# Six small transformer stages on one chip: a centred query weight, other orders on five engines, and three attention bodies without filler products

## The chip, the cores and the metric

The kernel runs on the 8 cores of one Trainium2 chip. The batch of 32 sequences is split over the cores, four sequences of 64 tokens each; no core talks to another. The time is the device time of the slowest core in microseconds (us). A core has five engines with queues of their own, each working through its own program in order and waiting on semaphores: TensorE (PE, matrix products; its weight loads are PEld), VectorE (DVE), ScalarE (ACT), GpSimd (POOL) and SyncE (SP, which issues DMAs).

## The reference

`x` is 32 x 64 tokens x 128 features and goes through six residual stages, each closed by a layer norm without scale or shift. Everything is float32.

```python
x = layernorm(x + linear_attention(x))                 # A: phi(q), phi(k) = elu + 1, 16 heads of 8
x = layernorm(x + cross_attention(x, ctx, causal))     # B: q = x @ Wq + bq; keys, values from ctx; softmax
x = layernorm(x + moe(x))                              # C: 2 shared + 4 routed experts, top 2, 128 -> 512 -> 128
x = layernorm(x + causal_attention_with_rope(x))       # D
x = layernorm(x + cross_attention(x, ctx, rel_bias, key_mask))  # E
x = layernorm(x + gelu_expert(x) * router_prob)        # F: h @ W2 + b2, times the softmax of 8 router logits
```

The layer norm of a row is (y - mean) / sqrt(var + 1e-5). A query of stage B is that times `Wq`, plus `bq`; since mean and deviation belong to the row, the same value comes from y @ (Wq - column means of Wq), scaled by the row's 1/deviation, plus `bq`.

## The kernel before

A core holds N = 256 tokens as two tiles `t` of 128 tokens, each of two sequences. Tokens stand on the partitions for sums, norms and softmax, and features on the partitions (transposed by TensorE, then copied out of PSUM by ACT) wherever a product follows. No planner orders anything: each engine's block at the end of its section is its program, and what an engine does next is the next call there. The order of the calls is therefore the schedule, and an instruction that waits holds up all behind it on its engine.

A norm has a fixed path. `collect` and `variance` (DVE) make mean and variance. Then 1/sqrt comes in one of two ways: by logarithm and exponential on ACT (`deviation` in the scalar block, stages in `BY_LOG` and the last tile), or as a power on GpSimd (`deviation` in the gpsimd block, after a further DVE instruction that adds eps). `normalize` (DVE) writes `x_new`, `turn_x` (PE) transposes it, `take_xT` (ACT) copies it out, and products use it.

Stage A ends in `lin_out` (PE) and the DVE steps `lin_sums` to `lin_residual`, which write `y_A`. The context's keys and values for B and E are projected by `project_context`, and `mask_keys_B` spreads the keys over eight masked copies (three on ACT, five on DVE).

An attention stage (B, D, E) has for each tile: scores into the two PSUM halves of `ps_s` (`scores`, line 419), the row maximum (`maximum`, line 994, one DVE instruction for the 1024 scores of a row), two subtractions (`shift`, line 1008), the exponential (`exponentiate`, line 745, on ACT), the transpose of the probabilities (`turn_probs`, line 433), their copy out (`take_probsT`), the products with the values (`attend`, line 460: 32 products of 18 columns for a tile), the division, the transpose of the heads (`turn_heads`) and the output product (`project_out`, line 471). `attention_body` holds these calls in each engine's block. In the body of D, calls for E are woven in (`following`): its seeds, its queries by `project` and `take_q`, its scores.

`keep_busy(bank, n)` (line 304) issues n products of the constant zero column `nothing` with 512 columns in bf16. Nothing reads them. They stand ahead of the first products (seven), behind the state products (three), and at ten further calls in B, D and E and around them.

Stages C and F take four hidden blocks for tile 0 (`first_tile`) while the norm of tile 1 is still under way, then those of tile 1; C goes on with 20 further blocks for both tiles at once (`hidden`, line 561, and `output`, line 577), the longest stretch of the kernel. The router logits are `gate` (line 538, with the bias at 537). In F they go through `router_shift`, `exponentiate_gate` (GpSimd, line 1210) and `router_weight`; `feed_forward_F` then adds b2 and the residual (line 1089), multiplies, and closes with the norm for tile 0 and then tile 1.

## Time and profile before

| | |
|---|---|
| median of 3 runs | 95.57 us (95.54 to 96.92) |
| profiled execution | 94.96 us, slowest core's span 93.0 us (core 2) |
| spans of the 8 cores | 92.0 to 93.0 us, granted clock 0.976 to 0.994 |
| busy on the slowest core | PE 80.1 us, PEld 58.7, DVE 51.6, ACT 48.2, POOL 22.6 |
| DMA | 6.73 MB, over by 28 us |

Times in the trace are us from the start of the span. Whatever lies between span and time (94.96 less 93.0) is start and end of the launch. The busy time of an engine is a mean over stages: what a stage is bound by is read from the chain of work that ended last and from the timeline, where an instruction's note in brackets says how long its engine had been idle and which instruction released it. Stages by time on the slowest core: A to 12, B 12 to 27, C 27 to 51, D 51 to 67, E 67 to 81, F and the last norm 81 to 91.

### The profile page before, as it was taken

What the parts mean: (1) busy time and instruction counts of PE and PEld (TensorE: products, weight loads), DVE (VectorE), ACT (ScalarE), POOL (GpSimd) and SP (SyncE); (2) the same over time, 40 slices, a digit from 0 to 9 for tenths busy, and PEclk for the clock granted to TensorE, in tenths of its full rate; (3) what the DMA queues carried; (4) which work ended last, traced back from release to release, by engine and by line L of the source; (5) the groups of instructions that cost most, each with busy time, mean ns of one, the idle gap of its engine ahead of it and who ended that gap; (6) DMA issues with size and microseconds to landing.
All of it is one profiled execution on the core that took longest, in us unless ns stands there. A gap on an engine that the chain in (4) does not pass through costs nothing.

```text
span 93.0 us, 1862 instructions; the slowest of 8 cores (92.0 to 93.0 us)
## 1 busy us (share of the span) xinstructions
PE 80.1 (86%) x691; PEld 58.7 (63%) x691; DVE 51.6 (56%) x162; ACT 48.2 (52%) x126; POOL 22.6 (24%) x30
## 2 busy tenths in 40 slices
PE   6998997999998999999999999899893999998300
PEld 2694553368676899999999683288521578667200
DVE  0206897997721159420224485988659487445660
ACT  4024087297264575645541658688553498255620
POOL 7411065000007920000000047970000001066500
PEclk9999999999999999999999999999999999999955
DMA  2699999999960000000000000000000000000000
GB/s 58 134 242 292 253 276 309 328 315 275 171 163 0 0 0 4 0 0 0 7 0 0 0 0 0 0 7 0 0 0 0 0 7 0 0 0 0 0 28 28
DMA packets 3049, 6.73 MB, mean 72 GB/s; under 512 B 353, under 2 KB 1633, under 8 KB 3042
## 3 DMA queue, kind: packets, MB, share of 16 engines
q1 hardware_dynamic: 2754, 6.44, 25.7%
q10 hardware_dynamic: 288, 0.20, 0.7%
q8 instruction: 5, 0.08, 0.4%
q14 instruction: 2, 0.02, 0.1%
HBM read 6.50 MB, written 0.13 MB: 71 GB/s over the span
## 4 chain that ended last, share of the span: by engine, by line
PE 67%; DVE 16%; ACT 7%; issue 4%; POOL 2%; POOLq 1%; ACTq 0%
PE ps_s L561 9%; PE ps_s L577 6%; PE ps_m L460 6%; DVE row_max L994 5%; PE ps_s L419 5%; PE ps_s L304 5%; PE ps_m L577 4%; PE ps_t L577 3%; PE ps_t L433 3%; DVE shifted L1008 3%; ACT probs L745 3%; PE ps_s L552 3%; PE ps_m L471 2%; POOL g_exp L1210 2%; DVE heads L924 2%
## 5 line engine op out<-in xcount | busy, mean ns | idle before, releaser
L784 ACT ACTIVATE shifted<-ps_s,pc 128x256 f32<-128x256 f32 (+1 forms) x36 | 14.5, 426 | 11.5 <-PE ps_s L561 8.0
L561 PE MATMUL ps_s<-xT,w_ff 128*128 128x256 f32 x40 | 11.9, 380 | 0.0
L994 DVE TENSOR_REDUCE row_max<-ps_s 128x16 f32<-128x1024 f32 x6 | 7.3, 1220 | 3.3 <-PE ps_s L419 3.3
L1193 POOL TENSOR_TENSOR rstd<-var_eps,minus_half 128x1 f32<-128x1 f32 x5 | 3.0, 596 | 23.1 <-DVE var_eps L937 23.1
L577 PE MATMUL ps_s<-w_ff,shifted 128*128 128x128 f32 x48 | 8.1, 280 | 0.1
L577 PEld LDWEIGHTS ps_s<-w_ff,shifted 128*128 128x128 f32 x48 | 7.4, 191 | 1.1 <-ACT shifted L784 0.5
L1008 DVE TENSOR_TENSOR shifted<-ps_s,row_max 128x512 f32<-128x512 f32 x12 | 7.7, 685 | 0.2
L1244 POOL TENSOR_TENSOR rel_keys<-rel,key_neg 128x1024 f32<-128x1024 f32 x2 | 4.7, 2350 | 12.5 <-DMA rel<-in_rel_table 12.5
L1235 POOL TENSOR_TENSOR k_heads_D<-qkT,pa 128x512 f32<-128x512 f32 x2 | 2.1, 1049 | 22.2 <-DVE qkT L989 22.2
L745 ACT ACTIVATE probs<-shifted 128x512 f32<-128x512 f32 x9 | 5.6, 631 | 3.6 <-DVE shifted L1008 3.6
L419 PE MATMUL ps_s<-k_heads_B,qT 64*64 64x512 f32 x32 | 4.8, 610 | 2.1 <-ACT qT L731 1.5
L433 PE MATMUL ps_t<-pa,probs 128*128 128x128 f32 x36 | 5.7, 281 | 0.6 <-ACT probs L745 0.4
L561 PEld LDWEIGHTS ps_s<-xT,w_ff 128*128 128x128 f32 x40 | 6.1, 192 | 0.0
L433 PEld LDWEIGHTS ps_t<-pa,probs 128*128 128x128 f32 x36 | 4.0, 140 | 2.9 <-ACT probs L745 2.5
L552 PE MATMUL ps_s<-xT,w_ff 128*128 128x128 f32 x32 | 5.4, 291 | 0.4 <-issue 0.4
L304 PE MATMUL ps_s<-nothing 128*128 128x512 bf16 x12 | 4.8, 527 | 0.9 <-POOL nothing L1248 0.9
L714 ACT ACTIVATE log_var<-mean_var,eps 128x1 f32<-128x1 f32 x7 | 2.0, 293 | 6.2 <-DVE mean_var L933 3.8
L577 PEld LDWEIGHTS ps_m<-w_ff,shifted 128*128 128x128 f32 x32 | 4.8, 191 | 0.4
L577 PE MATMUL ps_m<-w_ff,shifted 128*128 128x128 f32 x32 | 4.9, 274 | 0.0
L552 PEld LDWEIGHTS ps_s<-xT,w_ff 128*128 128x128 f32 x32 | 4.2, 191 | 1.0 <-issue 0.6
L577 PE MATMUL ps_t<-w_ff,shifted 128*128 128x128 f32 x32 | 4.6, 283 | 0.1
L1104 DVE SCALAR_TENSOR_TENSOR y_C<-ps_m,g_weights,y_C 128x128 f32<-128x128 f32 x4 | 1.2, 348 | 5.9 <-PE ps_m L577 5.9
(185 smaller groups left out, 168.2 us busy)
## 6 DMA issues: line engine op xcount, KB each, us to landing
w_ff<-in_w_experts SPq DMA_DIRECT2D x7, 512.0 KB, 11.0
pc<-in_pack_c SPq DMA_DIRECT2D x1, 605.0 KB, 8.7
rel<-in_rel_table SPq DMA_DIRECT2D x2, 256.0 KB, 16.4
b<-in_b_rows SPq DMA_DIRECT2D x1, 448.0 KB, 16.3
pb<-in_pack_b SPq DMA_DIRECT2D x1, 289.5 KB, 5.0
pa<-in_pack_a SPq DMA_DIRECT2D x1, 204.5 KB, 3.4
pb<-in_pack_b SPq DMA_DIRECT2D x1, 128.5 KB, 3.5
xT<-in_xT SPq DMA_DIRECT2D x1, 128.0 KB, 2.6
```

Source lines behind the costliest of these rows:

```text
L304: pe.matmul(bank_[:], nothing[:].broadcast_to([P, P]), nothing[:].broadcast_to([P, 512]), start=True, stop=True)
L419: mm = pe.matmul(ps_s[t][half][batch(b), :], q[rows_, batch(b)], k_heads[lay.name][rows_, t * BT + b, :, :], start=False, stop=True, skip_ ...
L433: mm = pe.transpose(ps_t[half][:, i * P:(i + 1) * P], probs[:, t, first:first + 2, :], ident)
L460: mm = pe.matmul(ps_m[t][batch(b), i * 2 * HV:(i + 1) * 2 * HV], probsT[:, t, i, batch(b)], v_heads[lay.name][:, t * BT + b, i, :], start= ...
L552: pe.matmul(h_bank[j % 3][:, tok(t)], w1(expert(f, 0), j), xT[:, 1 + 3 * f, tok(t)], start=True, stop=True).then_inc(s_mm1, 1)
L561: pe.matmul(h_bank[j % 3][:, 0:N], w1(e, j % FB), xT[:, 1 + 3 * f, :], start=True, stop=True)\
L577: pe.matmul(acc_bank[group][t][:, t * D:(t + 1) * D], h[:, (f * C_BLOCKS + j) % RING, tok(t)], w2(e, j % FB), start=first and (t == 0 or g ...
L745: act.activation(probs[:, t, some, :], shifted[:, t, some, :], ACT.Exp, scale=HD**-0.5 if lay is not LAYER_E else 1.0).then_inc(s_exp, 1)
L784: act.activation(h[:, k % RING, some], h_bank[j % 3][:, some], ACT.Relu if f == 0 else ACT.Gelu, bias=W("C_b1" if f == 0 else "F_b1")[:, j ...
L994: dve.tensor_reduce(row_max[:, t, :], ps_s_tile[t][:].rearrange("p (h k) -> p h k", k=S), AX.X, ALU.max)\
L1008: dve.tensor_tensor(shifted[:, t, some, :], ps_s[t][half][:].rearrange("p (h k) -> p h k", k=S), row_max[:, t, some].unsqueeze(2).broadcas ...
L1244: pool.tensor_tensor(rel_keys[:, t, :, :], rel[:], key_neg[:, t, :].unsqueeze(1).broadcast_to([P, H, S]), ALU.add)\
```

## The change

It is one program against another with five kinds of edit.

Queries of B: `centre_query_weight` makes Wq less its column means once, as two products into one PSUM region. `turn_y` transposes y_A itself, `project_rows` multiplies it with the centred weight, `scale_rows` (DVE) multiplies by 1/deviation, `turn_rows` transposes, `take_q` adds the bias. x_new of stage A is still made, later, for the residual. The norm of stage A moves from the power on GpSimd to the logarithm on ACT.

Context: keys and values are separate calls, keys of B ahead of `lin_out`, keys and values of E between the scores of B's two tiles; two of the eight masked copies of B's keys are made on GpSimd, four on ACT, two on DVE. ACT takes E's keys and values between its copies of xT(0,0) and xT(0,1).

Norms: `BY_LOG` and `BY_POWER` list each tile of each stage; tile 1 of stages B and C goes to GpSimd. Behind C, the statistics of tile 0 stand ahead of the last sum of tile 1. In F both statistics come ahead of both `normalize` calls.

Orders and parts: gate(0, 0) moves into `first_tile`, `turn_x` of tile 1 moves ahead of the last output there, D's rotated products are interleaved by tile and its first scores stand ahead of its value products, `take_q` of E's tile 1 moves ahead of the body's exponentials on ACT, `router_shift(0)` moves behind the statistics of tile 1, b2 of F is written into the accumulator by `open_last` and the DVE instruction that added it goes.

Filler: within the attention bodies, the calls ahead of and between `turn_probs` and `attend` go for tile 0 (four products in B, five in D, two in E); those that wait for the heads of tile 1 stay, less one in E. Outside the bodies, three before `lin_out` become one, and the ones before B's first `turn_x`, between D's `turn_x` calls and behind `first_tile` go.

```diff
--- before.py
+++ after.py
...
-BY_LOG = (1, 2, 3)
-LAST = (5, 1)
+BY_LOG = ((0, 0), (0, 1), (1, 0), (2, 0), (3, 0), (3, 1), (5, 1))
+BY_POWER = ((1, 1), (2, 1), (4, 0), (4, 1), (5, 0))
...
-KEYS_B_ACT, KEYS_B_DVE = range(0, 3), range(3, 8)
+KEYS_B_POOL, KEYS_B_ACT, KEYS_B_DVE = range(0, 2), range(2, 6), range(6, 8)
...
+            def centre_query_weight():
+                pe.wait_ge(s_pb, 16)
+                pe.wait_ge(s_minus_mean, 1)
+                pe.wait_ge(s_state, 1)
+                pe.matmul(ps_s[0][0][:, 0:P], ident, W("B_wq"), start=True, stop=False)
+                pe.matmul(ps_s[0][0][:, 0:P], minus_mean[:], W("B_wq"), start=False, stop=True)\
+                    .then_inc(s_centred_mm, 1)
+            def turn_y(t):
+                pe.wait_ge(s_y_A, t + 1)
+                pe.transpose(ps_t[0][:, tok(t)], y_A[:, t, :], ident).then_inc(s_yT_mm, 1)
+            def project_rows(t):
+                pe.wait_ge(s_yT, t + 1)
+                pe.wait_ge(s_centred, 1)
+                pe.matmul(ps_m[t][:, 0:P], yT[:, t, :], wq_centred[:], start=True, stop=True).then_inc(s_q_mm, 1)
+            def turn_rows(t):
+                pe.wait_ge(s_q_rows, t + 1)
+                pe.transpose(ps_m[t][:, P:2 * P], q_rows[:, t, :], ident).then_inc(s_proj, 1)
             def turn_x(n, t):
                 pe.wait_ge(s_x, normed(n, t))
+                if n == 0:
+                    pe.wait_ge(s_q, t + 1)
                 pe.transpose(turned_x(n, t), x_new[:, n, t, :], ident).then_inc(s_xT_mm, 1)
...
+                if lay is LAYER_B:
+                    pe.wait_ge(s_xT, t + 1)
...
                 n = lay.norm + 1
-                if lay is not LAYER_E:
-                    keep_busy(ps_m[0], 2 if lay is LAYER_B else 3)
                 turn_probs(lay, 0, 0)
-                keep_busy(ps_m[1], 1)
                 turn_probs(lay, 0, 1)
-                keep_busy(ps_m[1], 1)
                 attend(lay, 0, 0)
                 attend(lay, 0, 1)
                 turn_probs(lay, 1, 0)
@@ -501,7 +540,9 @@
                               start=True, stop=True).then_inc(s_marked, 1)
                     keep_busy(ps_t[0], 1)
                 else:
-                    keep_busy(ps_t[0], 2)
+                    keep_busy(ps_t[0], 2 if lay is LAYER_B else 1)
+                if lay is LAYER_E:
+                    open_last(0)
                 turn_heads(lay, 1)
...
                     if lay is LAYER_E:
-                        keep_busy(ps_s[1][1], 1)
-                    turn_x(n, 1)
-                    if lay is LAYER_E:
                         gate(1, 1)
...
+            def open_last(t):
+                pe.wait_ge(s_b2_in, 16)
+                pe.matmul(acc_bank[NE][t][:, t * D:(t + 1) * D], ones, b2[:, NS + NE, :], start=True, stop=False,
+                          skip_group_check=True)
...
                 for j in range(3):
                     hidden_half(f, j, 0)
+                if f == 0:
+                    gate(0, 0)
                 output(f, 0, 0)
                 hidden_half(f, 3, 0)
                 for j in range(1, HALF_BLOCKS):
+                    if j == HALF_BLOCKS - 1:
+                        if f == 1:
+                            open_last(1)
+                        turn_x(1 + 3 * f, 1)
                     output(f, j, 0)
...
-                    for t in range(T):
-                        gate(0, t)
+                    gate(0, 1)
...
                 lin_state(t)
-            keep_busy(ps_s[1][1], 3)
+            project_context_keys("B")
+            keep_busy(ps_s[1][1], 1)
             for t in range(T):
                 lin_out(t)
-            project_context(0, "B")
-            project_context(1, "E")
+            centre_query_weight()
+            project_context_values("B")
+            turn_y(0)
             pe.wait_ge(s_const, 1)
+            pe.wait_ge(s_centred, 1)
             masks(LAYER_B, 0)
-            keep_busy(ps_t[0], 1)
-            turn_x(0, 0)
-            project(LAYER_B, 0)
-            turn_x(0, 1)
+            project_rows(0)
+            turn_y(1)
+            turn_rows(0)
+            project_rows(1)
             scores(LAYER_B, 0, 0)
             scores(LAYER_B, 0, 1)
-            project(LAYER_B, 1)
+            project_context_keys("E")
+            turn_rows(1)
+            project_context_values("E")
+            for t in range(T):
+                turn_x(0, t)
             pe.wait_ge(s_vB, 1)
...
-            for t in range(T):
-                open_rotated(t)
+            open_rotated(0, 0)
+            open_rotated(0, 1)
+            open_rotated(1, 0)
             turn_x(2, 0)
-            keep_busy(ps_s[0][0], 1)
+            open_rotated(1, 1)
+            project_rotated(0, 0)
             turn_x(2, 1)
-            for t in range(T):
-                project_rotated(t)
+            project_rotated(0, 1)
+            project_rotated(1, 0)
+            project_rotated(1, 1)
             masks(LAYER_D, 0)
+            for half in range(HALVES):
+                scores(LAYER_D, 0, half)
             for t in range(T):
                 project_values(t)
-            for t in range(T):
-                if t:
-                    pe.wait_ge(s_rope_mul, 2 * T)
-                    masks(LAYER_D, t)
-                for half in range(HALVES):
-                    scores(LAYER_D, t, half)
+            pe.wait_ge(s_rope_mul, 2 * T)
+            masks(LAYER_D, 1)
+            for half in range(HALVES):
+                scores(LAYER_D, 1, half)
...
                 exponentiate(lay, 0, 0)
-                if lay is LAYER_E:
-                    take_q(LAYER_E, 1)
                 exponentiate(lay, 0, 1)
                 take_probsT(lay, 0, 0)
...
-                if lay is not LAYER_E:
+                if following:
                     deviation(lay.norm + 1, 1)
                 if not following:
                     activate(lay is LAYER_E, 3, t=0)
                 take_xT(lay.norm + 1, 1)
+                if following:
+                    take_q(following, 1)
...
-            take_context()
+            take_context_B()
+            mask_keys_B(KEYS_B_ACT[0:3])
+            take_centred()
+            take_yT(0)
+            deviation(0, 0)
+            mask_keys_B(KEYS_B_ACT[3:])
+            take_yT(1)
+            deviation(0, 1)
+            take_q(LAYER_B, 0)
+            take_q(LAYER_B, 1)
             take_xT(0, 0)
-            take_q(LAYER_B, 0)
+            take_context_E()
             take_xT(0, 1)
-            take_context_E()
-            take_q(LAYER_B, 1)
             attention_body(LAYER_B)
             feed_forward(0)
-            for t in range(T):
-                deviation(2, t)
+            deviation(2, 0)
             take_xT(2, 0)
...
+            def scale_rows(t):
+                dve.wait_ge(s_q_mm, t + 1)
+                dve.wait_ge(s_rstd_log, BY_LOG.index((0, t)) + 1)
+                dve.tensor_scalar(q_rows[:, t, :], ps_m[t][:, 0:P], rstd[:, t, :], None, ALU.mult).then_inc(s_q_rows, 1)
...
                     seed(1, 0)
-                if lay is LAYER_E:
-                    router_shift(0)
                 dve.wait_ge(s_y, lay.tile(1))
                 collect(n, 1, y_sum[1])
                 variance(n, 1)
+                if lay is LAYER_E:
+                    router_shift(0)
                 normalize(n, 1, y_sum[1])
...
-                dve.wait_ge(s_gate, first + 3)
-                dve.scalar_tensor_tensor(y_F[:, t, :], b2[:, NS + NE, :], g_probs[:, t, NR - 1:NR],
-                                         x_new[:, 4, t, :], ALU.mult, ALU.add).then_inc(s_sum_F[t], 1)
...
                         add_sum_C(t, SHARED_SUM + e, acc_bank[1 + e][t][:, t * D:(t + 1) * D], g_weights[:, t, e:e + 1])
+                        if e == NE - 1:
+                            dve.wait_ge(s_sum_C[t], SUMS)
+                            collect(2, t, y_C[:, t, :])
+                            if t == 0:
+                                variance(2, 0)
+                normalize(2, 0, y_C[:, 0, :])
+                variance(2, 1)
+                normalize(2, 1, y_C[:, 1, :])
...
-                    dve.wait_ge(s_sum_F[t], 1)
+                    dve.wait_ge(s_gate, GATE_STEPS + 2 * T + 3 * (t + 1))
                     dve.wait_ge(s_mm2[t], C_BLOCKS + F_BLOCKS)
                     dve.scalar_tensor_tensor(y_F[:, t, :], acc_bank[NE][t][:, t * D:(t + 1) * D],
-                                             g_probs[:, t, NR - 1:NR], y_F[:, t, :], ALU.mult, ALU.add)\
-                        .then_inc(s_sum_F[t], 1)
-                    dve.wait_ge(s_sum_F[t], 2)
+                                             g_probs[:, t, NR - 1:NR], x_new[:, 4, t, :], ALU.mult, ALU.add)\
+                        .then_inc(s_sum_F, 1)
+                    dve.wait_ge(s_sum_F, t + 1)
                     collect(5, t, y_F[:, t, :])
                     variance(5, t)
+                for t in range(T):
                     normalize(5, t, y_F[:, t, :])
...
-            lin_divide(1)
             dve.wait_ge(s_y_A, 1)
             collect(0, 0, y_A[:, 0, :])
+            variance(0, 0)
+            lin_divide(1)
             lin_residual(1)
-            variance(0, 0)
+            scale_rows(0)
             dve.wait_ge(s_y_A, 2)
             collect(0, 1, y_A[:, 1, :])
             variance(0, 1)
-            mask_keys_B(KEYS_B_DVE[0:1])
-            normalize(0, 0, y_A[:, 0, :])
-            mask_keys_B(KEYS_B_DVE[1:2])
-            normalize(0, 1, y_A[:, 1, :])
-            mask_keys_B(KEYS_B_DVE[2:])
+            mask_keys_B(KEYS_B_DVE)
+            scale_rows(1)
+            for t in range(T):
+                normalize(0, t, y_A[:, t, :])
             take_values_B()
             attention_body(LAYER_B)
...
-                pool.wait_ge(s_var, (n if n == 0 else n - len(BY_LOG)) * T + t + 1)
-                pool.tensor_tensor(rstd[:, t, :], var_eps[:, t, :], minus_half[:], ALU.pow).then_inc(s_rstd, 1)
+                pool.wait_ge(s_var, BY_POWER.index((n, t)) + 1)
+                pool.tensor_tensor(rstd[:, t, :], var_eps[:, t, :], minus_half[:], ALU.pow).then_inc(s_rstd_power, 1)
...
                 pool.tensor_copy(id16[:], ident)
+                pool.wait_ge(s_kT, 1)
+                mask_keys("B", slice(KEYS_B_POOL.start, KEYS_B_POOL.stop))
                 pool.wait_ge(s_pb, 16)
                 pool.tensor_copy(causal[:], W("causal")).then_inc(s_const, 1)
-                for t in range(T):
-                    deviation(0, t)
                 pool.wait_ge(s_mask_in, 16 * BT)
...
             add_output_bias(LAYER_B)
+            deviation(1, 1)
             add_key_mask()
+            deviation(2, 1)
             for t in range(T):
```

## Rows read from the trace of the kernel before

**Rows 1.** The page, part 4: the chain that ended last, share by engine.
```profile
PE 67%; DVE 16%; ACT 7%; issue 4%; POOL 2%; POOLq 1%; ACTq 0%
```

**Rows 2.** Windows, core 2: stretch, busy us (x count) by engine, granted clock, DMA.
```profile
33.00:36.00 3.00, 3.00 (x22) 2.79 (x21) 2.46 (x13) 2.13 (x6) 0.07 (x1) 1.00 0.01 3
61.50:65.50 4.00, 3.90 (x77) 3.51 (x77) 2.88 (x8) 3.44 (x9) 0.60 (x1) 1.00 0.02 4
70.70:72.10 1.40, 0.00 (x0) 0.00 (x0) 1.22 (x2) 0.74 (x3) 0.00 (x0) 1.00 0.00 0
```

**Rows 3.** Chain of waits in order of time, three pieces: start us, us, what.
```profile
0.88 3.17 PE ps_s L304 x7
...
31.20 0.22 PE ps_m L538 x2
...
60.63 0.21 PE ps_m L304
```

**Rows 4.** Timeline, end of stage A to B's first exponentials (start, us, engine, line).
```profile
11.05 0.29 DVE L915 TENSOR_TENSOR y_A<-heads,x_in 128x128 f32<-128x128 f32 x1
...
11.63 0.70 PE L352 MATMUL ps_s<-ctxT,pb 128*128 128x256 f32 x2
...
12.26 0.69 PE L355 MATMUL ps_s<-pb,ctxT 128*64 128x64 f32 x16
...
12.32 1.30 ACT L691 ACTIVATE k_heads_B<-kT_B,pa 128x256 f32<-128x256 f32 x3
...
13.85 0.27 ACT L724 COPY xT<-ps_m 128x128 f32<-128x128 f32 x1 [0.23 <-PE ps_m L361]
...
14.69 0.37 ACT L729 ACTIVATE qT<-ps_m,pb 128x128 f32<-128x128 f32 x1 [0.58 <-PE ps_m L376]
...
14.95 0.84 DVE L975 COPY v_heads_B<-ps_s 64x256 f32<-64x256 f32 x2
...
15.10 0.79 ACT L681 COPY v_heads_E<-ps_s 64x256 f32<-64x256 f32 x2
...
15.92 0.37 ACT L699 COPY kT_E<-ps_s 128x256 f32<-128x256 f32 x1
...
16.41 1.22 DVE L994 TENSOR_REDUCE row_max<-ps_s 128x16 f32<-128x1024 f32 x1 [0.62 <-PE ps_s L419]
...
18.39 1.23 ACT L745 ACTIVATE probs<-shifted 128x512 f32<-128x512 f32 x2 [1.20 <-DVE shifted L1008]
```

**Rows 5.** Timeline, the norm of B's tile 1 and the hidden blocks that follow.
```profile
28.40 0.41 DVE L958 TENSOR_SCALAR x_new<-ps_m,mean_var,rstd 128x128 f32<-128x128 f32 x1 [1.17 <-ACT rstd L719]
...
29.67 1.41 PE L552 MATMUL ps_s<-xT,w_ff 128*128 128x128 f32 x8 [0.40 <-issue]
```

**Rows 6.** Timeline, end of C to D's first scores.
```profile
50.47 0.35 DVE L1104 SCALAR_TENSOR_TENSOR y_C<-ps_t,g_weights,y_C 128x128 f32<-128x128 f32 x1 [0.32 <-PE ps_t L577]
...
51.95 0.77 DVE L958 TENSOR_SCALAR x_new<-y_C,mean_var,rstd 128x128 f32<-128x128 f32 x2 [0.52 <-ACT rstd L719]
...
56.06 1.09 PE L419 MATMUL ps_s<-k_heads_D,qkT 64*64 64x512 f32 x8
```

**Rows 7.** Timeline, the queries and scores of E's tile 1.
```profile
69.95 0.49 PE L376 MATMUL ps_m<-xT,pc 128*128 128x128 f32 x2
...
71.89 0.25 ACT L731 COPY qT<-ps_m 128x128 f32<-128x128 f32 x1
...
72.19 1.19 PE L419 MATMUL ps_s<-k_heads_B,qT 64*64 64x512 f32 x8 [1.54 <-ACT qT L731]
```

**Rows 8.** Timeline, norms by power, router and last norms of F.
```profile
82.12 0.56 POOL L1193 TENSOR_TENSOR rstd<-var_eps,minus_half 128x1 f32<-128x1 f32 x1 [2.90 <-DVE var_eps L937]
...
85.07 1.65 POOL L1210 TENSOR_TENSOR g_exp<-base_e,g_shifted 128x8 f32<-128x8 f32 x1 [0.78 <-DVE g_sum L1082]
...
87.69 0.35 DVE L958 TENSOR_SCALAR x_new<-y_F,mean_var,rstd 128x128 f32<-128x128 f32 x1 [0.67 <-POOL rstd L1193]
...
90.53 0.34 DVE L958 TENSOR_SCALAR x_new<-y_F,mean_var,rstd 128x128 f32<-128x128 f32 x1 [0.66 <-ACT rstd L719]
```

126 lines of the change are left out of this document (64 added, 62 removed).

## The prediction

> **What bounds the kernel now.** I read the page's chain first: two thirds of the span are TensorE, a sixth VectorE [rows 1]. Then the windows: in stage C TensorE never rests [rows 2], so that whatever moves C's start moves its end by the same. Then the timeline around each place that the diff touches, where the bracket of a row tells who let the engine go. The reader should see there that the attention bodies and the norms are chains through four engines, and that several links wait only because an engine has another call first. ACT takes E's second queries at 71.89 though their product had started at 69.95 [rows 7], and TensorE stands still for 1.4 us before its scores [rows 2]. The power on GpSimd releases the norm of F's tile 0, and DVE does nothing for tile 1 until that is done [rows 8].
>
> **The change part by part.** Negative is time won.
>
> *Front, B's queries.* Today the product for tile 0 waits for the whole norm, and qT starts at 14.69 [rows 4]. The new chain starts from y_A(0), ready at 11.34 [rows 4]: but PE comes to `turn_y(0)` only when the centred weight (0.44) and B's values (0.7) are through, near 11.8. Copy (0.27) to 12.3, product (about 0.5) to 12.9, scaling to 13.3, transpose to 13.65. There take_q(0) could start, but on ACT deviation(0,1) is ahead, and its mean comes from statistics that DVE makes behind scale_rows(0): mean near 13.7, Ln and Exp to 14.25. So qT near 14.2: won, 0.5. The masked keys: ACT's three take 1.30 for 3 [rows 4], GpSimd's two end near 11.1, the DVE's two near 14.4. None is later than qT(0).
>
> *What stands behind it.* DVE now has two normalizations and take_values_B (0.84 [rows 4]) between qT and the first maximum, which comes near 16.2, not 16.41 [rows 4]: 0.2 left of the 0.5. Then ACT: between take_q(1) and the first exponential stand xT(0,0) (0.27), E's keys (0.37), E's values (0.79) and xT(0,1) (0.27) [rows 4], and the first can't start before PE has done E's keys, turn_rows(1), E's values (a full pair takes 12.26 less 11.63, plus 0.6 [rows 4]) and turn_x(0,0), near 17.5. By overlap of their starts the four take 1.45: first exponential near 18.95, against 18.39 [rows 4], though its input is ready before 18. PE's scores for tile 1 come 0.7 later too, which costs the second maximum 0.3 and is covered by ACT's delay. Sum for front and B's body: **+0.45**. Bounds: -0.5 if the exponential isn't held, the whole gain of the queries; +1.2 if the 1.70 of ACT stands in full against the 0.5.
>
> *B to C.* Tile 1's norm waits on ACT behind three activations: x_new starts at 28.40, and its ACT release was 1.17 late [rows 5]. By the power on GpSimd (0.56 [rows 8]), which is otherwise waiting, it starts 0.3 earlier; the transpose no longer stands behind the last output, so the eight hidden products come about 0.5 before 29.67 [rows 5]. gate(0,0), 4 products of which a pair is 0.22 [rows 3], leaves the path into a place where PE waited for the first activation anyway: -0.4. Together **-0.9**; bounds -1.0 and -0.5 (only the first part). C itself is all TensorE and passes it on.
>
> *C to D.* Last sum of tile 1 ends at 50.82, x_new(0) starts at 51.95 [rows 6]. With tile 0's statistics ahead, x_new(0) starts near 51.4; tile 1 now has the 0.56 power and the eps instruction and starts near 52.7, which is 0.3 late, but its rotated products then run behind tile 0's. The last product by cosines ends 0.2 later than now, yet its sum is all that the first scores wait for, because the value products (0.6) have gone behind them: scores near 55.6 against 56.06 [rows 6]. The values then delay the scores of tile 1 by 0.2, under DVE's maximum of tile 0. **-0.4**; bounds -0.6 and +0.3 (the late tile 1 decides).
>
> *Filler in the bodies.* Eleven products of 0.21 each [rows 3]. The two or three ahead of turn_probs fill a wait for the exponential: nothing. Of the two between, one is under the ACT copy; the other may hold attend by 0.1. D and E: **-0.1** together, B nothing, since ACT is late there; bounds -0.84 (two in B and in D on the chain, 4 x 0.21) and 0. The others outside are covered: -0.
>
> *E's second queries.* Product at 69.95, 0.5 later it is there, nothing ahead on ACT: qT at 70.5 instead of 71.89, scores at 70.85 instead of 72.19 [rows 7], the second maximum straight behind the shifts of tile 0. E's body was bound by just this chain: **-1.3**; bounds -1.35 and -0.9. Behind it `turn_probs` meets an exponential that is ready at 72.0.
>
> *E to F.* Statistics before router_shift(0) (-0.57 on x_new(1)), transpose ahead of the last output and no filler: the copy, gate(1,1), its shift and the power g_exp come earlier by **-0.5**; bounds -0.57 and -0.2. router_shift(0) is 0.4 later, covered by that power of tile 1 on GpSimd.
>
> *Tail.* Today x_new(0) waits till 87.69 for GpSimd and only then come five instructions for router and sum, the statistics, ACT's pair and x_new(1) at 90.53 [rows 8]: 2.84. With g_exp(1) ready at 86.2 (85.07 + 1.65 - 0.5 [rows 8]) and tile 0's statistics through at 86.4, DVE goes on at once: three router steps to 87.0, sum 87.4, statistics 87.95, ACT 88.6, x_new(1) at 88.65. That is 1.9 before 90.53, 1.4 of it new; one instruction of 0.36 has gone as well. **-1.4**; bounds -1.5 and -0.9 (GpSimd late). Its output DMA is still the last.
>
> Sum: 0.45 - 0.9 - 0.4 - 0.1 - 1.3 - 0.5 - 1.4 = **-4.2**. The profiled execution took 94.96, its span 93.0: 90.8 by it. The median of the runs, 95.57, is 0.6 above; I take the sum from the median: **91.4**.
>
> **TensorE's clock.** The fillers keep TensorE working, so the loss that could follow is the clock. The first seven took 0.45 each, double the 0.21 of later ones [rows 3]: the lower level, 1.2 of 2.4 GHz. But all of 61.5 to 65.5, a stretch of D with no filler, was granted 1.00, and so was 70.7 to 72.1 with no product at all [rows 2]. Without the eleven, such stretches grow by some 1 to 1.5 us, while the 1.4 us pause of E goes. I cost it at nothing. The Trainium skill, "TensorE: Matmul & The Clock Gate", section "Part 4: PE-mode transpose", speaks against this: transposes, it says, don't count as busy in the same way and the full clock doesn't engage for them. By that rule bodies that are mostly transposes and narrow products would fall to half rate once the fillers are gone; the trace so far disagrees, since D's stretch is mostly these.
>
> **The rivals.**
> - *The clock falls in the bodies* (slower). PE's part of the chain in a body is about 5 us; half rate for half of each adds 2.5, three times 7.5: 91.4 + 7.5 = **98.9**. It decides once 6.1 us of chain run at half rate (4.2 + 1.9 for 2%). For it: that rule, and the start at 0.45. Against: 1.00 in every window here. 0.06.
> - *B's front costs more*, with ACT's calls ahead of the exponential at +1.2, and the tail or C to D at their dear ends: -4.2 + 0.75 + 0.5 + 0.7 = -2.2: **93.3**. For it: three engines' orders must fit there. 0.17.
> - *The gains don't reach the end*: the bodies take a wait elsewhere, and E's queries give less because the maximum (DVE) follows at 1.22 for each tile [rows 4]. B to C -0.5, E -0.9, tail -0.9, front +1.2: -1.1, **94.5**, within 2%. 0.11.
> - *More than the sum*: the exponential isn't held (-0.5) and the fillers were on the chain (-0.84): -4.2 - 0.95 - 0.74 = -5.9, **89.7**; half of it is as likely. 0.12.
> - That the fillers do nothing at all is part of the forecast, not a rival.
>
> **How the numbers follow.** The forecast itself (90.5 to 92.4) has 0.54. The range of 8 in 10 takes in half of the better and most of the dearer case: 90.0 to 93.4. Two per cent, 1.9 us, is what a measurement tells from no change: faster means below 93.66. Faster 0.54 + 0.12 + 0.17 = 0.83; within 2% 0.11; slower 0.06.
>
> **What would show it.** The first exponential of B near 18.9 behind E's values on ACT; first hidden products of tile 1 0.5 nearer to those of tile 0; D's scores 5.2 us after C's last sum started, not 5.6; no stop of TensorE before E's second scores; two x_new at the end less than 1 us apart; granted clock 1.00 until TensorE's last product. Wrong would be: a granted clock below 1 inside a body, or queries in B no earlier than before.

## The result, and the profile after

| | before | after |
|---|---|---|
| median, two measurements | 96.06 us (95.54 to 96.92, 4 runs); 95.79 us (94.92 to 96.43, 10 runs) | 91.06 us (90.78 to 91.3, 4 runs); 90.81 us (90.44 to 90.91, 6 runs) |
| ratio after : before, 95% interval | | 0.948 [0.938, 0.959]; again 0.949 [0.944, 0.954] |
| profiled execution, slowest core's span | 94.96, 93.0 us | 91.13, 88.6 us |

The kernel is 5% faster; the forecast was 91.4. The medians are over all executions; the ratios leave out those that ran slow on one die as a whole or over 1.5% above the kernel's fastest, which occur with every kernel. Cores start their work 7.0 to 8.2 us into the span, as their inputs come in, so the two traces are compared by a chain that begins later: from stage A's first state product to the start of the last x_new. It is 82.50 us before and 78.05 after, and agrees within 0.06 us over the cores (core 0 after 0.2 more, in the front). The change is worth **4.45 us** of chain, where the prediction's sum says 4.2.

The page of the kernel after: busy time, TensorE's granted clock by slice, and the chain by engine.

```profile
PE 77.0 (87%) x686; PEld 57.7 (65%) x686; DVE 53.3 (60%) x159; ACT 49.3 (56%) x130; POOL 23.4 (26%) x32
...
PEclk9999999999999999999999999999999999999995
...
PE 64%; DVE 12%; ACT 9%; DMA 6%; POOL 3%; issue 3%; SPq 0%; ACTq 0%; POOLq 0%
```

Against [rows 1] VectorE has lost a quarter of its share of the chain. The clock stays up till TensorE's last product. A core's mean clock alone does not tell a fall: cores 0, 2 and 7 of the profiled kernel before have 0.976 and 0.977, yet on each all windows up to TensorE's last product (86.8 us on core 2) read 1.00, and only the idle end of the span, from 88 us on, reads 0.50. A fall that costs time shows as a lower mean together with a longer span. Windows of core 6 after, over D's body from its second transposes on and over E's queries and scores:

```profile
61.70:65.40 3.70, 3.49 (x49) 2.60 (x47) 2.71 (x9) 2.65 (x8) 0.00 (x0) 1.00 0.00 0
67.40:71.20 3.80, 3.46 (x22) 1.00 (x22) 2.96 (x5) 1.68 (x6) 0.00 (x0) 1.00 0.00 0
```

In E TensorE now works 3.46 of 3.80 us, where it had stood for 1.4 us [rows 2].

**Front and B's body.** Timeline of core 6 after, to be read against [rows 4]:

```profile
14.34 0.35 ACT L794 ACTIVATE qT<-ps_m,pb 128x128 f32<-128x128 f32 x1
...
14.75 1.19 PE L458 MATMUL ps_s<-k_heads_B,qT 64*64 64x512 f32 x8 [0.73 <-ACT qT L794]
...
16.20 1.23 DVE L1056 TENSOR_REDUCE row_max<-ps_s 128x16 f32<-128x1024 f32 x1
...
17.59 0.27 ACT L789 COPY xT<-ps_m 128x128 f32<-128x128 f32 x1 [0.51 <-PE ps_m L402]
17.75 0.38 ACT L766 COPY kT_E<-ps_t 128x256 f32<-128x256 f32 x1
...
18.01 0.79 ACT L737 COPY v_heads_E<-ps_t 64x256 f32<-64x256 f32 x2
...
18.83 0.27 ACT L789 COPY xT<-ps_m 128x128 f32<-128x128 f32 x1
18.99 1.15 ACT L810 ACTIVATE probs<-shifted 128x512 f32<-128x512 f32 x2
```

Four ACT calls stand in a row from 17.59 and the exponential follows without a gap. It has no bracket: its input was ready, and only ACT's own order held it, where before it waited for DVE.

**The norm of B's tile 1 and its hidden products** [rows 5], **and C to D** [rows 6], core 6 after:

```profile
27.86 0.36 PE L576 MATMUL ps_m<-pc,xT 128*128 128x4 f32 x2
...
28.58 0.41 DVE L1014 TENSOR_SCALAR x_new<-ps_m,mean_var,rstd 128x128 f32<-128x128 f32 x1 [0.70 <-POOL rstd L1258]
...
29.78 0.91 PE L590 MATMUL ps_s<-xT,w_ff 128*128 128x128 f32 x6
...
50.27 0.33 DVE L1163 SCALAR_TENSOR_TENSOR y_C<-ps_t,g_weights,y_C 128x128 f32<-128x128 f32 x1
...
51.02 0.35 DVE L1014 TENSOR_SCALAR x_new<-y_C,mean_var,rstd 128x128 f32<-128x128 f32 x1
...
52.31 0.35 DVE L1014 TENSOR_SCALAR x_new<-y_C,mean_var,rstd 128x128 f32<-128x128 f32 x1 [0.67 <-POOL rstd L1258]
...
55.27 1.19 PE L458 MATMUL ps_s<-k_heads_D,qkT 64*64 64x512 f32 x8 [0.28 <-DVE qkT L1051]
```

The wait for tile 1's deviation is down from 1.17 to 0.70 and released by GpSimd, and the gate of tile 0 (27.86) stands ahead of the norm. From the start of C's last sum to D's first scores it is 5.00 us instead of 5.59, though tile 1's x_new comes 1.29 behind tile 0's.

**E's second queries** [rows 7] **and the tail** [rows 8], core 6 after:

```profile
69.10 0.49 PE L417 MATMUL ps_m<-xT,pc 128*128 128x128 f32 x2
...
69.42 0.38 PE L310 MATMUL ps_t<-nothing 128*128 128x512 bf16 x1
...
69.62 0.27 ACT L796 COPY qT<-ps_m 128x128 f32<-128x128 f32 x1 [0.58 <-PE ps_m L417]
...
69.94 1.19 PE L458 MATMUL ps_s<-k_heads_B,qT 64*64 64x512 f32 x8
...
82.41 1.64 POOL L1275 TENSOR_TENSOR g_exp<-base_e,g_shifted 128x8 f32<-128x8 f32 x1 [0.86 <-DVE g_sum L1144]
...
85.54 0.32 DVE L1014 TENSOR_SCALAR x_new<-y_F,mean_var,rstd 128x128 f32<-128x128 f32 x1
...
86.28 0.35 DVE L1014 TENSOR_SCALAR x_new<-y_F,mean_var,rstd 128x128 f32<-128x128 f32 x1 [0.43 <-ACT rstd L785]
```

ACT waits for the product and takes it at once: 0.84 us from product to scores, not 2.24. At the end the two x_new are 0.74 us apart instead of 2.84.

### The profile page after: what moved, and what is told of

Read it like the earlier page. It is cut to its first block, busy times and chain, and to the rows that moved or that the text cites. A ratio compares the mean times of both kernels' runs of the same rounds, so it can differ in the third digit from the quotient of the medians.

```text
span 88.6 us, 1864 instructions; the slowest of 8 cores (87.4 to 88.6 us)
## 1 busy us (share of the span) xinstructions
PE 77.0 (87%) x686; PEld 57.7 (65%) x686; DVE 53.3 (60%) x159; ACT 49.3 (56%) x130; POOL 23.4 (26%) x32
## 4 chain that ended last, share of the span: by engine, by line
PE 64%; DVE 12%; ACT 9%; DMA 6%; POOL 3%; issue 3%; SPq 0%; ACTq 0%; POOLq 0%
PE ps_s L599 10%; PE ps_s L615 6%; PE ps_m L503 6%; DMA pa<-in_pack_a 6%; PE ps_s L458 5%; PE ps_m L615 4%; PE ps_s L590 3%; PE ps_t L615 3%; DVE row_max L1056 3%; PE ps_m L514 3%; PE ps_t L474 2%; ACT probs L810 2%; POOL g_exp L1275 2%; DVE heads L994 2%; DVE shifted L1070 2%
## 5 line engine op out<-in xcount | busy, mean ns | idle before, releaser
L310 PE MATMUL ps_s<-nothing 128*128 128x512 bf16 x8 | 3.5, 599 | 0.9 <-POOL nothing L1313 0.9
L615 PEld LDWEIGHTS ps_t<-w_ff,shifted 128*128 128x128 f32 x32 | 4.1, 191 | 0.3 <-ACT shifted L849 0.3
L829 ACT COPY probsT<-ps_t 128x512 f32<-128x512 f32 x6 | 3.4, 586 | 0.6 <-PE ps_t L474 0.4
```

The source lines that it names most:

```text
L310: pe.matmul(bank_[:], nothing[:].broadcast_to([P, P]), nothing[:].broadcast_to([P, 512]), start=True, stop=True)
L615: pe.matmul(acc_bank[group][t][:, t * D:(t + 1) * D], h[:, (f * C_BLOCKS + j) % RING, tok(t)], w2(e, j % FB), start=first and t == 0 and g ...
```

## The experiments

Twelve kernels ran, the kernel after once more among them. "Chain" is the measure above; where a core's clock fell, the chain is that of the cores that kept it. My theory was the prediction's: the gain is in the order of the calls and the body fillers matter little. The rivals were that the fillers' cost is the gain, that they protect a clock which the trace of before shows only as kept, and that single parts pay less than the sum books for them.

### The kernel after again, and with the body fillers put back

> The changed kernel itself, unedited, beside the kernels of this call. What it tells: whether its gain over before beyond the 4.4 us of the chain is the kernel before losing clock on single cores. My theory: its chain from the state products to the last norm is 78.05 us on every core, and no core of any execution has a granted clock under 0.98, while before has cores at 0.96 with 1.2 us more; median 91.0 to 91.2 us. Rival (the rest is the launch or the machine): before's cores at 0.96 do not explain its median, or the changed kernel has such cores too.

Measured 90.81 us, 0.949. In no execution of it did any core's mean clock lie below 0.986. The kernel before, in the same series, had in most executions a core at 0.958 to 0.976 with a span of 93.5 to 94.3 us beside cores of about 92.5.

```diff
                 n = lay.norm + 1
+                if lay is LAYER_B:
+                    keep_busy(ps_t[0], 2)
+                elif lay is LAYER_D:
+                    keep_busy(ps_m[0], 3)
                 turn_probs(lay, 0, 0)
+                keep_busy(ps_m[1], 1)
                 turn_probs(lay, 0, 1)
+                keep_busy(ps_m[1], 1)
```

> The changed kernel with the eleven filler products of the three bodies put back (B's first two into another PSUM bank, which is free there; the rest as before). My theory: they lie in waits for ACT and cost 0.1 to 0.2 us in D and E together, so 91.1 to 91.3 us beside the changed kernel's 91.06, and D's first attend starts at most 0.1 us later after the first exponential. Rival, fillers on the chain: two each in B, D and E at 0.21, so +1.0 to +1.3 us, 92.1 to 92.4. Rival, the clock: if the bodies without filler had lost rate, this one would be faster than the changed kernel by the loss.

Measured 91.19 us (90.96 to 91.39), 0.956 [0.951, 0.962]; chain 78.35, 0.30 more. By body: 0.13 in B, 0.12 in D, 0.06 in E. The fillers were on the path in all three, by 0.6 of a product in B and in D and 0.3 of one in E, but they are no large part of 4.45 us.

### The kernel before without the body fillers

```diff
-                if lay is not LAYER_E:
-                    keep_busy(ps_m[0], 2 if lay is LAYER_B else 3)
                 turn_probs(lay, 0, 0)
-                keep_busy(ps_m[1], 1)
                 turn_probs(lay, 0, 1)
-                keep_busy(ps_m[1], 1)
```

> The kernel before with only the eleven filler products of the bodies taken out. My theory: -0.1 to -0.3 us (about 0.998 of before), the clock stays at full rate although E's stop of 1.4 us is still there and has two fillers less behind it. Rival, fillers on the chain: -0.84 us (0.991). Rival, the clock: some windows between 60 and 80 us show a granted clock below 1.00 and the time is 2.5 us or more above before.

Measured 95.39 us (94.54 to 105.39), 0.998 [0.993, 1.003]. The chain of the cores that keep the clock is 0.27 shorter (82.23), which is what the theory said and what a ratio of 0.998 amounts to. In the profiled execution two cores fall. Windows of two cores (columns as in [rows 2]), core 5 in E and then core 7 in B:

```profile
71.00:72.00 1.00, 0.09 (x2) 0.09 (x5) 0.64 (x2) 0.93 (x3) 0.00 (x0) 0.91 0.00 0
72.00:73.00 1.00, 1.00 (x8) 0.31 (x8) 0.00 (x0) 0.39 (x1) 0.00 (x0) 0.50 0.00 0
...
20.00:21.00 1.00, 1.00 (x31) 0.92 (x28) 0.72 (x2) 1.00 (x3) 0.00 (x0) 1.00 0.97 340
21.00:22.00 1.00, 1.00 (x6) 0.83 (x7) 0.63 (x3) 0.48 (x2) 0.00 (x0) 0.54 1.06 290
```

And TensorE's timeline of core 5 there, in D and then in E:

```profile
59.80 1.19 PE L433 MATMUL ps_t<-pa,probs 128*128 128x128 f32 x8 [1.15 <-ACT probs L741]
...
71.91 2.08 PE L419 MATMUL ps_s<-k_heads_B,qT 64*64 64x512 f32 x8 [1.54 <-ACT qT L727]
```

The clock fell as TensorE came out of the 1.54 us stop ahead of E's second scores, and these took 2.08 us, not 1.19 [rows 7]. E's body lost 1.4 us by it on core 5, B's body 1.2 on core 7. These are falls inside bodies, but nothing shows that the missing fillers brought them: the kernel before has the same stop in E with all its fillers, and in the same series the span of its slowest core was 93.5 us or more in 12 of 17 executions, against 6 of 12 here. Nor does a stop alone decide. The 1.15 us ahead of D's first transposes, bare of filler, left all eight cores of this execution at 1.00, and so did the 1.54 us of E on all eight cores of the profiled kernel before.

### E's second queries: early in the kernel before, late in the kernel after

```diff
                 exponentiate(lay, 0, 0)
-                if lay is LAYER_E:
-                    take_q(LAYER_E, 1)
                 exponentiate(lay, 0, 1)
...
                 take_xT(lay.norm + 1, 1)
+                if following:
+                    take_q(following, 1)
```

> The kernel before with one edit: ACT takes E's second queries right behind their product instead of behind the first exponential. My theory: E's chain from its first scores to the last output product takes 10.8 us instead of 12.1 (-1.3), TensorE's stop is gone, and with it the cores at a granted clock of 0.96: best runs 93.3, median 93.4 to 93.8 us, so that the median falls by more than 1.3. Rival (the lost clock of single cores comes from B, not from E's stop): -1.3 us in the best run and in the median alike, cores at 0.96 stay. Rival (another wait takes its place): under 0.5 us.

Measured 93.66 us (93.47 to 95.51), 0.979 [0.974, 0.984]; chain 81.24, 1.26 less, all of it in E's body. The median fell by 2.13 us, 0.9 more than the chain: five of the six executions lie within 93.47 to 93.8, and no core at 0.96 is left in any of the six. In the sixth (95.51) one core took 2 us longer at a mean clock of 0.993.

The same edit undone in the kernel after:

> The changed kernel with that one edit undone: ACT takes E's second queries behind the first exponential again, and the bodies still have no filler. My theory (the fillers became dispensable because the stop of TensorE in E is gone): +1.3 us on the chain of every core, and on top of it single cores that fall to the lower clock in E, with a granted clock of 0.97 or less and 1.2 to 3 us more, in at least a third of the executions: median 92.9 to 94. Rival (the clock of the changed kernel does not hang on this): exactly +1.3, 92.3 to 92.5 us, and no core under 0.98.

Measured 93.67 us (92.91 to 98.0), 0.977 [0.971, 0.984], that is 2.86 us above the kernel after. Cores that kept the clock lost 1.22 in E's body (chain 79.27); cores 4, 5 and 6 lost 2.6 to 2.7. Timeline of core 5, then windows of core 5 and core 0:

```profile
70.77 2.05 PE L458 MATMUL ps_s<-k_heads_B,qT 64*64 64x512 f32 x8 [1.54 <-ACT qT L796]
```

```profile
71.00:72.00 1.00, 1.00 (x8) 0.14 (x3) 0.00 (x0) 0.25 (x1) 0.00 (x0) 0.50 0.00 0
...
71.00:72.00 1.00, 1.00 (x12) 0.42 (x5) 0.31 (x1) 0.00 (x0) 0.00 (x0) 1.00 0.00 0
```

Both cores stood for 1.54 us at the same place of the same program; one went on at 1.2 GHz, the other at 2.4. Core 7, on core 5's die, also stood for 1.54 us and stayed at 1.00. That stop is a risk for each core, and the slowest of eight sets the time. The edit of one line is worth 1.2 by order and 1.6 by the clock. Whether body fillers would lessen the risk here was not run; in the kernel before, which has them, cores fell in most executions.

### D's first scores behind its value products again

```diff
             masks(LAYER_D, 0)
-            for half in range(HALVES):
-                scores(LAYER_D, 0, half)
             for t in range(T):
                 project_values(t)
+            for half in range(HALVES):
+                scores(LAYER_D, 0, half)
```

> The kernel after with one part undone: D's first scores stand behind its value products again. Theory (the value products, 0.6 us, only moved from ahead of the scores to behind): D's opening to its first scores 5.34 + 0.3 to 0.6 us, since the rotated queries' sum is waited for anyway for a part of it; D's body gives 0.0 to 0.2 of it back; the time 0.3 to 0.5 above the kernel after. Rival (the scores wait for the rotated sum whatever stands ahead of them, and the 0.45 between the traces came from the norm's order): under 0.1, the same time.

Measured 92.24 us (92.13 to 92.34), against 95.74 of the kernel before in the same series: 1.2 to 1.4 above the kernel after, where 0.3 to 0.5 was expected. The order itself cost 0.21 of chain (0.26 before the scores, 0.04 back in the body). The rest is the clock again, this time in D: in each of the four executions one to four cores were at 0.973 to 0.975. TensorE's timeline of core 0, and its windows:

```profile
56.64 1.14 PE L458 MATMUL ps_s<-k_heads_D,qkT 64*64 64x512 f32 x8
58.99 1.20 PE L474 MATMUL ps_t<-pa,probs 128*128 128x128 f32 x8 [1.21 <-ACT probs L810]
60.32 1.58 PE L503 MATMUL ps_m<-v_heads_D,probsT 128*64 128x18 f32 x32
61.84 1.12 PE L474 MATMUL ps_t<-pa,probs 128*128 128x128 f32 x4
```

```profile
60.50:61.00 0.50, 0.50 (x20) 0.50 (x18) 0.50 (x2) 0.50 (x2) 0.50 (x1) 0.91 0.00 0
61.00:61.50 0.50, 0.50 (x12) 0.50 (x14) 0.27 (x1) 0.50 (x2) 0.07 (x1) 0.50 0.17 33
...
64.50:65.00 0.50, 0.50 (x16) 0.40 (x14) 0.29 (x1) 0.00 (x0) 0.00 (x0) 1.00 0.00 0
```

With the value products gone to the front, nothing stands between the scores of tile 1 and the first probabilities: TensorE stops for 1.21 us. The fall comes only 1.6 us behind the end of that stop, with TensorE busy in between, so it is the comparison with the kernel after, not the place, that ties the two. In the kernel after the value products stand between the two tiles' scores and the same wait is 0.59, on core 5:

```profile
59.08 1.19 PE L474 MATMUL ps_t<-pa,probs 128*128 128x128 f32 x8 [0.59 <-ACT probs L810]
```

In the kernel before three fillers stood in it. The four transposes take 1.12 us at the lower level, 0.66 at the upper, and the core loses 1.2 us up to E's first scores. The edit that I had priced for its order alone also keeps the clock in D's body, with useful work in place of filler. Why nearly the same stop in the kernel before without fillers (1.15 us) took no core of the profiled execution down is open.

### The fillers that are left

```diff
                               start=True, stop=True).then_inc(s_marked, 1)
-                    keep_busy(ps_t[0], 1)
-                else:
-                    keep_busy(ps_t[0], 2 if lay is LAYER_B else 1)
...
                     project(following, 0)
-                    keep_busy(ps_t[0], 1)
                     scores(following, 0, 0)
                     scores(following, 0, 1)
                     turn_x(n, 1)
-                    keep_busy(ps_t[0], 1)
                     project(following, 1)
-                    keep_busy(ps_t[0], 1)
...
             project_context_keys("B")
-            keep_busy(ps_s[1][1], 1)
```

> The changed kernel without any filler product but the seven at the start and the one that marks a bank as free for ACT: nine more are gone, those that wait for heads and queries of tile 1 in B, D and E and the one before the first stage's output. My theory: the clock holds through transposes and narrow products, granted 1.00 until TensorE's last product on every core, time as the changed kernel's within 0.2 us (91.0). Rival (transposes do not keep the clock): a granted clock below 1.00 in windows of the bodies and 2.5 us or more for each body that falls, 93.5 to 98.5.

The edit takes out eight products, not nine. Measured 92.17 us (90.77 to 92.59), 0.953 [0.944, 0.963]. The profiled execution has the chain of the kernel after, 78.05, and no core fell in it; the two executions without a fallen core took 90.77 and 91.05 us, as the theory said. In the four others one to three cores, on either die, were at 0.972, with spans of 89.7 to 90.2 us, and the times were 92.1 to 92.6. None of the ten executions of the kernel after has such a core. So the fillers that are left cost nothing, and the count, four of six against none of ten, speaks for their keeping the clock; but no profile caught such a fall, so neither its place nor its price is shown. The one stop over 0.5 us that only this kernel has is 0.69 us ahead of the transpose of tile 1's heads in B, where two of the eight stood. Of the eight, the four in D's woven part alone:

> The kernel after without the four single filler products that stand in D's and E's woven part, between D's last bodies and E's first scores; every other filler stays. Taking all the fillers behind the first seven away left the undisturbed chain at 78.05 us but put cores at a granted clock of 0.972 and spans of 89.7 to 90.2 in four of six executions. Theory (it is D to E, where TensorE works in short pieces between calls of ACT and DVE, that those four protect): most executions have a core at about 0.97 with a span of 89.5 to 90.2, and the median is 91.5 to 92.5. Rival (the losses come from B, the norms or the tail, whose fillers stay here): no core under 0.986, chain 78.05, time 90.8 to 91.1.

Measured 90.96 us (90.81 to 91.42), 0.954 [0.949, 0.959]; chain 78.05; no core below 0.986 in six executions. The theory missed and the rival held: these four protect nothing that these runs show. Which of the other four does (one in the front, two in B, one in E), or whether it takes several, is open.

### The gate, the norms of the tail

```diff
-                if f == 0:
-                    gate(0, 0)
                 output(f, 0, 0)
...
                 if f == 0:
-                    gate(0, 1)
+                    for t in range(T):
+                        gate(0, t)
```

> The kernel after with one part undone: gate(0, 0), four narrow products, back behind the hidden products of the second tile, beside gate(0, 1), as in the kernel before. Theory (the gate left TensorE's path for a place where TensorE waited anyway): from B's last output product to the first product of D's opening 23.27 + 0.35 to 0.46 us, so 23.6 to 23.75, and the time 0.3 to 0.45 above the kernel after, 91.2. Rival (the earlier place costs the same on TensorE, as it is not waiting there): 23.2 to 23.35 and 90.9, and the 0.46 measured between the traces has come from elsewhere.

Measured 91.25 us (91.12 to 92.4), 0.959 [0.952, 0.967]; from B's last output product to D's first opening product 23.72 us instead of 23.27: 0.45, as expected. Four products whose pair takes 0.22 in the chain [rows 3] cost the whole of their length, because C hands on every delay.

In the kernel before, both statistics of F ahead of both norms:

```diff
                     variance(5, t)
+                for t in range(T):
                     normalize(5, t, y_F[:, t, :])
```

> The kernel before with one edit: in F both normalizations stand behind both statistics, so that DVE does not wait for GpSimd's power before the router steps of tile 1. b2 is still added by DVE. My theory: from the start of the last router power to the last norm 4.2 us instead of 5.46 (-1.2 to -1.3; the remaining 0.35 of the 1.59 is the instruction that adds b2), time 94.5 us by the median. Rival (GpSimd's power of tile 0 ends the wait in any order): under 0.4 us.

Measured 93.9 us (93.81 to 95.12), 0.985 [0.977, 0.992]; the last g_exp to the last x_new 4.43 us, not 5.45. The order alone gives 1.02, less than I expected. DVE's timeline at its end:

```profile
87.58 0.35 DVE L1089 SCALAR_TENSOR_TENSOR y_F<-b,g_probs,x_new 128x128 f32<-128x128 f32 x1
...
88.78 0.31 DVE L958 TENSOR_SCALAR x_new<-y_F,mean_var,rstd 128x128 f32<-128x128 f32 x1
89.52 0.34 DVE L958 TENSOR_SCALAR x_new<-y_F,mean_var,rstd 128x128 f32<-128x128 f32 x1 [0.43 <-ACT rstd L719]
```

The sum with b2 at 87.58 is what the kernel after no longer has; with its 0.35 (0.39 from start to start) 1.4 of the 1.58 are explained. The last 0.2 no run takes apart. The median fell by 1.89 us, 0.9 more than the order gives: in three of the four executions no core is below 0.981, though the stop of 1.54 us in E stands as before. Four executions do not tell whether that is the edit or chance.

### B's first exponential, and a faster kernel

E's keys are copied by ACT while it waits between B's queries:

```diff
+            project_context_keys("E")
             scores(LAYER_B, 0, 0)
             scores(LAYER_B, 0, 1)
-            project_context_keys("E")
...
             take_q(LAYER_B, 0)
+            take_keys_E()
             take_q(LAYER_B, 1)
```

> The changed kernel with E's keys projected in TensorE's 0.7 us pause ahead of B's scores and copied by ACT in its 2 us pause behind the first queries, instead of among the four ACT calls ahead of B's first exponential. My theory (B's first exponential is held by ACT's queue, 0.56 us): it starts 0.6 to 0.8 us earlier after the first scores, and the kernel takes 0.4 to 0.6 us less than the changed one, 90.5 us. Rival (TensorE's order or DVE's maximum holds B's body, ACT only happens to be last): under 0.2 us. If the front were covered by a later wait, nothing.

Measured 90.17 us (89.7 to 90.49), 0.945 [0.940, 0.950]; chain 77.32, 0.73 less, from B's first scores to its first exponential 3.49 us instead of 4.24. Then two more calls out of the way:

```diff
                 take_probsT(lay, 0, 1)
+                if lay is LAYER_B:
+                    take_xT(0, 1)
...
             take_context_E()
-            take_xT(0, 1)
...
+            normalize(0, 0, y_A[:, 0, :])
             scale_rows(1)
-            for t in range(T):
-                normalize(0, t, y_A[:, t, :])
+            normalize(0, 1, y_A[:, 1, :])
```

> The kernel after with E's keys ahead of E's context on ACT, and two more calls taken out of the way of B's first exponential: the copy of the transposed second rows (take_xT(0, 1)) stands behind B's probability copies of tile 0, and the first normalization stands ahead of the second scaling on DVE. Theory (B's first exponential is held by ACT's order, link after link): from B's first scores to its first exponential 3.2 to 3.4 us instead of the 3.49 of the earlier keys alone and the 4.24 of the kernel after; the time 0.1 to 0.3 us below 90.17, about 90.0. Rival (with the keys moved the exponential waits for the maximum and the shift, no longer for ACT): 3.49 stays, and the time is 90.2. Second rival (the later copy holds E's first products or the hidden products behind): the gain of the body is given back by the end of B, 90.2 to 90.5.

Measured **89.97 us** (89.58 to 90.09, 7 runs), 0.943 [0.939, 0.948]; chain 77.15, first exponential 3.33 us behind the scores. Timeline of core 7:

```profile
13.99 0.36 ACT L764 COPY kT_E<-ps_t 128x256 f32<-128x256 f32 x1
...
16.51 0.27 ACT L790 COPY xT<-ps_m 128x128 f32<-128x128 f32 x1 [0.51 <-PE ps_m L401]
16.63 1.29 DVE L1073 TENSOR_TENSOR shifted<-ps_s,row_max 128x512 f32<-128x512 f32 x2
16.67 0.79 ACT L736 COPY v_heads_E<-ps_t 64x256 f32<-64x256 f32 x2
17.48 1.15 ACT L811 ACTIVATE probs<-shifted 128x512 f32<-128x512 f32 x2
```

Each of the two versions takes calls from between the second queries and the exponential, and each time the exponential moves up: 4.24, 3.49, 3.33. The exponential still has no bracket, so E's values (0.79) still stand in its way. But little is left there: the first of the two subtractions (`shifted`, 16.63 + 1.29 for both) is through near 17.3, by an estimate from that row, so the exponential could start at most 0.2 us earlier. The Trainium skill, "TensorE: Matmul & The Clock Gate", section "Architectural detail: the array is 16× 32×32, not 1× 128×128", says that ScalarE takes its queue strictly first in, first out; the rows agree, for with its input ready the exponential waited in all three versions for the calls written ahead of it.

## Why the prediction was right, and where it was not

Term by term, each from the traces of before and after:

| step | predicted | measured |
|---|---|---|
| front and B's body | +0.45 | +0.28 |
| B to C | -0.9 | -0.81 |
| C to D | -0.4 | -0.46 |
| D's body | -0.1 with E | -0.08 |
| E's second queries | -1.3 | -1.32 (its filler 0.06 among them) |
| E to F | -0.5 | -0.49 |
| tail | -1.4 | -1.58 |
| sum | -4.2 | -4.45 (the rows, rounded, add up to -4.46) |

- **Front.** Counted from the first state product, the queries came 0.52 earlier (0.5 predicted), the scores 0.61, and the exponential 1.02 later behind the scores. The link was named rightly: four calls of ACT, which I put at 17.5 and 1.45 us long and which began at 17.59 (17.42 on the clock of the trace before, whose first state product comes 0.17 sooner) and took 1.40. I booked nothing for B's fillers, "since ACT is late there"; they were worth 0.13.
- **B to C.** The gate gave 0.45 by the run that put it back (0.4 predicted). The other 0.36 is what the two traces leave for the earlier hidden products, not 0.5; no run undoes that part.
- **C to D.** The size held in sum. Putting the order of scores and values back costs 0.26 of it ahead of the scores and 0.21 by the end of D's body. The other 0.20 must lie with the norms, the interleaved products and the filler between the transposes; no run takes these apart.
- **Fillers in the bodies.** This term is mis-sized: 0.1 predicted, 0.30 measured in the kernel after and 0.27 in the kernel before. It lies within the bounds given.
- **E's second queries.** 1.26 alone in the kernel before, 1.22 undone in the kernel after: mechanism and size as predicted.
- **E to F.** The size is as predicted, by the two traces alone; no run undoes these edits.
- **Tail.** The mechanism held. From the end of g_exp to the last x_new it took 2.23 us, not the 2.45 that I had added up: the router steps 0.68 instead of 0.8 and ACT's pair 0.56 instead of 0.65.
- **The clock at nothing.** For the program as a whole that held: no core of the kernel after fell, and taking the body fillers alone out of the kernel before shows no loss either. The reason that I gave does not carry so far. I took 1.00 in the windows of one core in one execution for a proof that the bodies need no protection, when the kernel before was already losing clock on single cores in most of its executions. The column of the granted clock is no full witness either: over the seven products at the start it reads 9 (windows of 0.9 to 4.0 us read 1.00), although each takes 0.45 us [rows 3]. Inside the bodies the products' own times bear it out, 0.66 us for four transposes. What keeps the clock in the kernel after is in part two other edits, which shorten stops: the early query copy that of E (1.54 to 0.14, from the row at 69.42 + 0.38 to that at 69.94; 0.35 where that filler is gone too), the value products that of D (1.21 to 0.59). Undo either, and single cores drop to 1.2 GHz, for 1.2 to 1.5 us each time. Both were undone only without body fillers; what fillers would do in these stops is not shown.
- **From span to median.** The profiled execution plus the sum gave 90.8, and I wrote 91.4, because the median of before lay 0.6 above its profiled execution. The median of after came to 91.06 and 90.81, level with the lower number. The 0.6 was in part clock lost by single cores of the kernel before, which the change took away as well. The early query copy alone brought the median 0.9 us more than the chain; so did the later norms of F, in four executions and with E's stop in place, so that the stop of E cannot be called the whole reason.

The rival "the clock falls in the bodies" was priced for all bodies and all cores, 7.5 us. The runs show its real shape: one body, some of the cores, 1.2 to 1.5 us. Where it was profiled it followed a stop of 1.21 or 1.54 us, but for core 7 in B. The Trainium skill, "TensorE: Matmul & The Clock Gate", section "Part 4: PE-mode transpose", which spoke for that rival, says that the full clock does not engage for transposes. That is not borne out here: in the kernel after, the 3.7 us of D's body shown above, mostly transposes and narrow products, are granted 1.00 with two zero products near their end and none before, the kernel with only the marking product left there kept 1.00 there in its profiled execution too, and in the kernel with the late scores core 0 went back from 0.50 to 1.00 at about 64.3, in a stretch of transposes and output products.

## What to carry to other kernels

Price each call by the gap it stands in: a wait is bought out by the engine that has another call first, and moving that call by one place was worth 1.2 us in E, 0.7 in B, 0.45 at the gate. Before filler is taken out, find the stops that it shortens, and close them by useful work or an earlier input; then look at the clock of every core in several executions, since the profiled one may show none of the loss. A stop that costs nothing in order can still cost the slowest of eight cores more than the whole order is worth.

## What the runs showed of the hardware

- The same stop of the same program takes one core down to 1.2 GHz and leaves its neighbour at 2.4: 1.54 us in E, 1.21 us in D. It may also leave all eight up: 1.54 us in the profiled kernel before, 1.15 us in D without fillers. Yet core 7 of the kernel before without fillers fell in B with no stop over 0.64 us in the 8 us ahead. What separates the cores is open.
- At 1.2 GHz the eight score products take 2.05 to 2.08 us instead of 1.19, four transposes 1.12 instead of 0.66, the 32 products of 18 columns 1.58 instead of 1.18: the narrow ones lose least, and a fall costs 1.2 to 1.5 us, not the double of a body.
- Eight short products of zeros, which cost the chain nothing (78.05 with and without), may decide over it: without them a core was at 0.972 in four of six executions, with them in none of ten. No profile caught such a fall.
